# Fifteen warm-up products and two idle ones, GpSimd takes the first queries' low half, the maxima run ahead of the fourth projection, both banks of ps_m in turn, and the value bias enters at the split

### What is the reference?

```python
x = y + attn(layernorm(y))          # y: (16, 512, 128), 16 heads of 64
out = x + ffn(layernorm(x))

# attn
q, k, v = (t @ W.T + b for W, b in ((Wq, bq), (Wk, bk), (Wv, bv)))
att = softmax(q @ k.T / 8)
attn = (att @ v) @ Wo.T + bo
# ffn: 2 shared experts, and 16 routed ones of which each token takes the 4 likeliest
shared = sum(gelu(x @ up_s.T) @ down_s.T)
routed = sum(gate_e * gelu(x @ up_e.T) @ down_e.T)      # gate: top 4 of softmax(x @ router.T)
```

### Which lines change?

- 15 warm-up products of zeros in place of 19, and two more after the first transposes.
- The first projections and maxima are put in another order: `queries_scores(0, 0)` goes ahead of the fourth projection, and the second product for the values goes behind the last maxima's scores.
- ScalarE also writes the first queries in float32 to `gl`, and GpSimd computes their low half from there; VectorE no longer does.
- ScalarE rounds the fourth group of weights and the router's in step 0 instead of ahead of it.
- In ps_m, keys, queries, values and the transposed o of a step take the two banks in turn, and the waits on TensorE change with that.
- The value bias is added where the transposed o is split into halves (on ScalarE and VectorE). The 24 products `weigh_bias`, `output_bias` and the two small splits go.
- The first two chunks of the value product of step 0 move from slot 21 to slot 15.

```diff
@@ -22,7 +22,8 @@
 DH = 64
-WARM = 19
+WARM = 15
+WARM_TURNED = 2
@@ -30,20 +31,21 @@
               gates1=3, gates2=4, gates3=10, gates4=11, x1=0, stats0=1, stats1=2, stats2=6, ln=0,
-              ln_lo=0, diff=0, bias=0, small=10, gate_lo=2)
+              ln_lo=0, diff=0, small=10, gate_lo=2)
...
 DVE_FIRST = dict(q_lo=14, k_step=15, k_lo=None, v=None)
-PE_FIRST_FILL = (2, 3)
+PE_FIRST_FILL = (0, 2)
 ACT_FIRST_V = 4
+ACT_FIRST_W = 9
 DVE_FIRST_V = {1: (0, 1), 3: (2, 3)}
-PE_FIRST_PV = {21: (0, 1), 24: (2, 3)}
+PE_FIRST_PV = {15: (0, 1), 24: (2, 3)}
 PE_SECOND_V = 5
...
 DVE_SECOND_K_LO = 3
-POOL_FIRST_W_LO = 1
+POOL_FIRST_W_LO = 3
@@ -174,6 +172,10 @@
+        def v_bias(x):
+            col = 2 * PAIRS + x % PAIRS
+            return b_col[:, col:col + 1]
+
         def high(t):
@@ -188,7 +190,7 @@
         def proj_bank(x, which):
-            return (ps_s, ps_o, ps_m)[x][:, which, :] if x < 3 else ps_m[:, 0, :]
+            return (ps_s, ps_o)[x][:, which, :] if x < 2 else ps_m[:, 1 if x == 3 else (x + which) % 2, :]
@@ -201,7 +203,10 @@
         def wo_bank(x):
-            return ps_m[:, x == X - 1, :]
+            return ps_m[:, x == X - 2, :]
+
+        def turn_bank(x):
+            return ps_m[:, x % 2 if x > 0 else 1, :]
@@ -216,7 +221,7 @@
                 return (ps_m if kc < 2 else ps_z)[:, kc % 2, :]
-            return ps_m[:, 1, :]
+            return ps_m[:, kc % 2 if (g, kc) != (1, 1) else 0, :]
@@ -282,21 +287,29 @@
-            def first_keys(x):
+            def first_steps(x):
                 pool.wait_ge(S["k_in"], x + 1)
                 nc.gpsimd.tensor_tensor(blocks(x, NB, NB - 1), blocks(x, 0, NB - 1), blocks(x, 1, NB - 1),
                                         ALU.subtract).then_inc(S["kstep_ok"], 1)
+
+            def first_keys_lo(x):
                 pool.wait_ge(S["kstep_ok"], x + 1)
                 nc.gpsimd.tensor_tensor(lows(x), blocks(x, NB - 1, NB), high(blocks(x, NB - 1, NB)), ALU.subtract).then_inc(S["klo_ok"], 1)
-            first_keys(0)
+            first_steps(0)
+            first_keys_lo(0)
+            def first_queries_lo(x):
+                pool.wait_ge(S["qhi_ok"], x + 1)
+                nc.gpsimd.tensor_tensor(q_lo[:, x, :], gl[:, x, :], q_hi[:, x, :], ALU.subtract).then_inc(S["qlo_ok"], 1)
+
             pool.wait_ge(S["first_q"], 1)
+            first_queries_lo(0)
+            pool.wait_ge(S["first_q"], 2)
             nc.gpsimd.tensor_copy(q_hi[:, 1, :], gl[:, 1, :]).then_inc(S["qhi_ok"], 1)
-            first_keys(1)
-            pool.wait_ge(S["qhi_ok"], 2)
-            pool.wait_ge(S["qlo_ok"], 1)
-            nc.gpsimd.tensor_tensor(q_lo[:, 1, :], gl[:, 1, :], q_hi[:, 1, :], ALU.subtract).then_inc(S["qlo_ok"], 1)
+            first_steps(1)
             pool_weights_lo(2)
+            first_keys_lo(1)
+            first_queries_lo(1)
@@ -369,7 +382,7 @@
                     act.wait_ge(S["wo"], x // 2)
-                act.activation(oT_hi[:, x % 2, :], ps_m[:, 0, :], ACT.Copy).then_inc(S["oTh_ok"], 1)
+                act.activation(oT_hi[:, x % 2, :], turn_bank(x), ACT.Identity, bias=v_bias(x)).then_inc(S["oTh_ok"], 1)
@@ -398,9 +411,9 @@
-            def second_queries():
-                act.wait_ge(S["proj"], 4)
-                act.activation(gl[:, 1, :], proj_bank(1, 1), ACT.Identity, bias=b_col[:, 1:2]).then_inc(S["first_q"], 1)
+            def queries_in(x):
+                act.wait_ge(S["proj"], 2 * x + 2)
+                act.activation(gl[:, x, :], proj_bank(x, 1), ACT.Identity, bias=b_col[:, x:x + 1]).then_inc(S["first_q"], 1)
@@ -410,17 +423,13 @@
             queries_hi(0)
+            queries_in(0)
             keys_in(1)
-            second_queries()
+            queries_in(1)
             weights_hi(2)
...
             v_hi(0, 1)
-            weights_hi(3)
-            act.activation(bv_hi[:, :], b_col[:, 2 * PAIRS:3 * PAIRS], ACT.Copy).then_inc(S["bv_ok"], 1)
-            act.wait_ge(S["rw_in"], 16)
-            act.activation(rw_hi[:, :], rw32[:, :], ACT.Copy).then_inc(S["rw_ok"], 1)
-
             for x in range(X):
@@ -436,6 +445,10 @@
                         v_hi(0, 3)
+                    if x == 0 and at == ACT_FIRST_W:
+                        weights_hi(3)
+                        act.wait_ge(S["rw_in"], 16)
+                        act.activation(rw_hi[:, :], rw32[:, :], ACT.Copy).then_inc(S["rw_ok"], 1)
                     if x == 1 and at == ACT_SECOND_V:
@@ -604,12 +617,8 @@
                 dve.wait_ge(S["oTh_ok"], x + 1)
-                nc.vector.tensor_tensor(oT_lo[:, x % 2, :], ps_m[:, 0, :], oT_hi[:, x % 2, :], ALU.subtract).then_inc(S["oTl_ok"], 1)
-
-
-            def output_bias():
-                dve.wait_ge(S["b_turned"], 1)
-                nc.vector.tensor_tensor(b_out[:, :], ps_m[:, 1, 0:1], b_col[:, 3 * PAIRS:3 * PAIRS + 1], ALU.add).then_inc(S["b_out_ok"], 1)
+                nc.vector.scalar_tensor_tensor(out=oT_lo[:, x % 2, :], in0=turn_bank(x), scalar=v_bias(x), in1=oT_hi[:, x % 2, :],
+                                               op0=ALU.add, op1=ALU.subtract).then_inc(S["oTl_ok"], 1)
@@ -618,8 +627,7 @@
                 if x % PAIRS == BIAS_WITH:
-                    dve.wait_ge(S["b_out_ok"], 1)
-                    nc.vector.scalar_tensor_tensor(out=dst, in0=ps_m[:, 0, :], scalar=b_out[:, :], in1=dst,
+                    nc.vector.scalar_tensor_tensor(out=dst, in0=ps_m[:, 0, :], scalar=b_col[:, 3 * PAIRS:3 * PAIRS + 1], in1=dst,
                                                    op0=ALU.add, op1=ALU.add).then_inc(S["acc_ok"], 1)
@@ -638,14 +646,11 @@
             dve.wait_ge(S["b_in"], 16)
-            queries_lo(0)
...
             def small_lows():
-                dve.wait_ge(S["bv_ok"], 1)
-                nc.vector.tensor_tensor(bv_lo[:, :], b_col[:, 2 * PAIRS:3 * PAIRS], bv_hi[:, :], ALU.subtract).then_inc(S["bv_ok"], 1)
                 dve.wait_ge(S["rw_ok"], 1)
@@ -898,9 +901,9 @@
-            def turn_o():
+            def turn_o(x):
                 for t in range(NB):
-                    ins = tr(ps_m[:, 0, t * P:(t + 1) * P], o_sb[:, t, :], ident[:, :])
+                    ins = tr(turn_bank(x)[:, t * P:(t + 1) * P], o_sb[:, t, :], ident[:, :])
                 ins.then_inc(S["oT"], 1)
@@ -914,15 +917,6 @@
-            def weigh_bias():
-                pe.wait_ge(S["bv_ok"], 2)
-                for j in range(PAIRS):
-                    c, d = AT[("o", j)], ps_m[:, 1, 0:1]
-                    wait_weights(c)
-                    ins = three(d, w_hi[:, c, :], w_lo[:, c, :], bv_hi[:, j:j + 1], bv_lo[:, j:j + 1],
-                                start=j == 0, stop=j == PAIRS - 1)
-                ins.then_inc(S["b_turned"], 1)
-
             def turn_x1(b):
@@ -959,22 +953,24 @@
             ins.then_inc(S["xT"], 1)
+            keep_warm(WARM_TURNED, ps_o[:, 0, :])
             pe.wait_ge(S["xT_hi_ok"], 1)
-            for x in range(2):
-                for which in range(2):
-                    project(x, which)
+            project(0, 0)
+            project(0, 1)
+            project(1, 0)
             pe.wait_ge(S["k_in"], 1)
             pe.wait_ge(S["qhi_ok"], 1)
             queries_scores(0, 0)
-            pe.wait_ge(S["qlo_ok"], 1)
+            project(1, 1)
+            pe.wait_ge(S["first_q"], 1)
             queries_scores(0, 1)
             project_v(0, 0)
-            project_v(0, 1)
             pe.wait_ge(S["k_in"], 2)
-            pe.wait_ge(S["first_q"], 1)
+            pe.wait_ge(S["first_q"], 2)
             queries_scores(0, 2)
             pe.wait_ge(S["max_ok"], 1)
             queries_scores(0, 3)
+            project_v(0, 1)
             pe.wait_ge(S["neg_ok"], 1)
@@ -1019,7 +1015,7 @@
                     if x == 1 and at == PE_SECOND_V:
-                        pe.wait_ge(S["qlo_ok"], 3)
+                        pe.wait_ge(S["kstep_ok"], 3)
                         project_v(1, 0)
@@ -1029,38 +1025,49 @@
                     if at == place["proj_k"] and x + 2 < X:
-                        if x > 1:
-                            pe.wait_ge(*((S["acc_ok"], sums(x - 2)) if adds_up(x - 2) else (S["oTl_ok"], x - 1)))
-                        if x == 0:
-                            pe.wait_ge(S["vlo_ok"], 1)
-                        if x == 1:
-                            pe.wait_ge(S["kstep_ok"], 3)
+                        pe.wait_ge(*((S["vlo_ok"], 1) if x == 0 else (S["qlo_ok"], 3) if x == 1
+                                      else (S["vlo_ok"], 6) if x == 2 else (S["oTl_ok"], x - 1)))
+                        if x == PAIRS + 5:
+                            pe.wait_ge(S["diff_ok"], 1)
                         project(x + 2, 0)
                     if at == place["proj_q"] and x + 2 < X:
-                        pe.wait_ge(*((S["vlo_ok"], 2) if x == 0 else (S["kstep_ok"], x + 3)))
+                        if x == 0:
+                            pe.wait_ge(S["vlo_ok"], 2)
+                        elif x == 1:
```

(46 more changed lines are left out.)

### Where does the old version spend its time?

One profiled execution on the slowest core, in us unless ns is written; L12 is line 12 of the kernel. 1 busy time (PEld: TensorE's weight loads), 2 busy tenths in 40 slices (PEclk: granted clock), 3 DMA queues, 4 the chain that ended last, 5 costly groups with the idle time before them and its releaser, 6 DMA issues.

```text
span 228.6 us, 6434 instructions; the slowest of 8 cores (227.9 to 228.6 us)
## 1 busy us (share of the span) xinstructions
PE 217.2 (95%) x2660; PEld 121.6 (53%) x2660; DVE 183.2 (80%) x302; ACT 138.5 (61%) x249; POOL 174.8 (76%) x175
## 2 busy tenths in 40 slices
PE   7899899999999999999999899999998999999993
PEld 2323556555665665555656555566565557444430
DVE  3488899997998798888979998888898726597464
ACT  2597776659674777575747555866464457539430
POOL 1099799998887898889899987777778863475551
PEclk9999999999999999999999999999999999999999
DMA  6992000000000000000000000000000000000011
GB/s 131 257 296 80 0 3 6 0 4 0 3 3 0 3 3 0 3 4 0 3 0 3 3 1 3 3 0 3 1 3 3 0 3 3 0 0 4 1 46 46
DMA packets 4109, 5.28 MB, mean 23 GB/s; under 512 B 624, under 2 KB 2288, under 8 KB 4080
## 3 DMA queue, kind: packets, MB, share of 16 engines
q1 hardware_dynamic: 3808, 4.74, 7.3%
q10 hardware_dynamic: 272, 0.13, 0.2%
HBM read 4.35 MB, written 0.52 MB: 21 GB/s over the span
## 4 chain that ended last, share of the span: by engine, by line
PE 67%; DVE 21%; issue 6%; ACT 4%; POOL 1%; POOLq 0%; DVEq 0%; ACTq 0%
PE ps_s L869 15%; DVE mx L586 6%; PE ps_o L861 5%; PE ps_o L862 5%; PE ps_o L863 5%; PE ps_z L835 4%; PE ps_m L795 4%; PE ps_m L799 3%; PE ps_m L796 3%; PE ps_o L951 3%; PE ps_s L877 3%; DVE o_sb L597 3%; PE ps_m L903 3%; ACT p L435 2%; DVE q_lo L574 2%
## 5 line engine op out<-in xcount | busy, mean ns | idle before, releaser
L316 POOL TENSOR_TENSOR p_lo<-p 128x512 bf16<-128x512 f32 x126 | 133.1, 1081 | 23.3 <-ACT p L435 23.2
L435 ACT ACTIVATE p<-ps_s 128x512 f32<-128x512 f32 x128 | 69.7, 596 | 55.0 <-PE ps_s L869 29.5
L586 DVE TENSOR_REDUCE mx<-ps_z 128x2 bf16<-128x1024 f32 x60 | 73.3, 1221 | 7.4 <-PE ps_z L835 7.0
L861 PE MATMUL ps_o<-vt,p 128*128 128x65 bf16 x512 | 56.2, 193 | 0.6 <-DVE o_sb L597 0.4
L861 PEld LDWEIGHTS ps_o<-vt,p 128*128 128x128 bf16 x512 | 47.6, 97 | 16.2 <-issue 4.8
L862 PE MATMUL ps_o<-vt,p 128*128 128x64 bf16 x512 | 56.2, 195 | 0.0
L863 PE MATMUL ps_o<-vt,p_lo 128*128 128x65 bf16 x512 | 55.8, 192 | 0.0
L862 PEld LDWEIGHTS ps_o<-vt,p 128*128 128x128 bf16 x512 | 47.7, 97 | 5.7
L863 PEld LDWEIGHTS ps_o<-vt,p_lo 128*128 128x128 bf16 x512 | 47.8, 99 | 0.0
L869 PE MATMUL ps_s<-q_hi,kt 64*128 64x512 bf16 x128 | 25.0, 387 | 2.4 <-ACT p L435 1.8
L869 PE MATMUL ps_s<-q_hi,k_lo 64*128 64x512 bf16 x128 | 24.3, 376 | 0.0
(11 more groups left out here) (171 smaller groups left out, 377.8 us busy)
## 6 DMA issues: line engine op xcount, KB each, us to landing
w<-w SPq DMA_DIRECT2D x12, 256.0 KB, 7.9
x1T<-yT SPq DMA_DIRECT2D x1, 512.0 KB, 8.3
outT<-o_st SPq DMA_DIRECT2D x4, 128.0 KB, 1.8
y_tok<-y SPq DMA_DIRECT2D x1, 256.0 KB, 9.4
y_tok<-y ACTq DMA_DIRECT2D x1, 128.0 KB, 2.8
y_tok<-y SPq DMA_DIRECT2D x1, 128.0 KB, 3.4
w<-w SPq DMA_DIRECT2D x1, 128.0 KB, 7.0
b_col<-b_cols SPq DMA_DIRECT2D x1, 12.5 KB, 5.7
```

The costliest lines, as they stand in the source:

```text
L316: nc.gpsimd.tensor_tensor(p_lo[:, h, kc, :], p32[:, h, kc, :], p_hi(h, kc), ALU.subtract).then_inc(S["plo_ok"], 1)
L435: act.activation(p32[:, h, kc, :], ps_s[:, s % 2, :], ACT.Exp, scale=SCALE).then_inc(S["exp_ok"], 1)
L586: nc.vector.tensor_reduce(mx[:, x % 2, :, t], max_banks(x, t)[:, :, :], AX.X, ALU.max).then_inc(S["max_ok"], 1)
L861: mm(d, ph, vh, start=(kc == 0 and t == 0), stop=False, skip_group_check=True)
```

### What were the times without the change?

| | us |
|---|---|
| median of three runs | 230.35 (229.97 to 230.39) |
| profiled execution | 230.43 |
| its span on the slowest core | 228.6 |
| TensorE busy | 217.2 (95%) |
| VectorE busy | 183.2 (80%) |
| GpSimd busy | 174.8 (76%) |
| ScalarE busy | 138.5 (61%) |

### What was expected?

After the first microseconds TensorE was taken to bound the kernel, except in layer-norm steps, where VectorE does. Start 1.0 + bias 0.7 + banks 1.5 - splits 0.3 = 2.9 us faster: 227.5 us, between 225.7 and 229.8.

### Did it help?

Faster: a run takes 0.89% less time than it did.

The changed kernel takes 228.19 us (median of four runs, 228.05 to 228.30) against 230.23 us for the kernel before beside it: 0.9911 of the time, with an interval of 0.9898 to 0.9925, so about 2.0 us faster. The profiled execution's slowest core spans 226.5 us (before: 228.6). TensorE is busy for 216.2 us of it, VectorE for 181.0, ScalarE for 139.7 and GpSimd for 176.2.

A forecast was written before the change was run, and what follows sets the result against it.

The forecast's parts named there:

- The start: Ahead of step 0: four fewer warm-up products give about 0.8 us; the net of the start is put at 1.0 us.
- its extra 1.15 us: GpSimd's added time ahead of its first low half of exponentials, some 1.15 us, expected to be made up within step 0.
- The bias product: Step 4, which holds its 24 products, lasts 12.1 us and the next step of its kind 11.4: 0.7 us gained.
- The longer splits of o: Reading the bias lengthens ScalarE's and VectorE's splits about 0.08 us each; three or four on the chain, 0.3 us lost.
- The banks: The weight load for the queries' projection stood behind key steps 13 times, 6.7 us, mostly hidden; 1.5 us gained.
- a refilled product costs 0.1 to 0.2 us more than one in a run: In the chain of waits, the cost taken per product at the key-step waits, behind the 1.5 us gain.
- The way to the other side, a clock lost in the gap behind the transposes: With fewer zeros TensorE runs the start at half speed, 3.5 us more, giving 231 us; chance of slower 0.08.

### Why was the prediction right in sign and range, and where its terms were off?

The forecast was 227.5 us (225.7 to 229.8) as the sum of four terms; the kernel takes 228.19 us, 2.0 us faster than before for 2.9 forecast. The main causes of the gain, each timed alone in the kernel before: fewer warm-up products 0.75 us, the value bias at the split 0.7 us, the banks in turn 1.1 us. They add up to 2.5 us; the fourth part, the new order of the start, takes 0.4 us back (the whole start alone is 0.3 us faster, its warm-up part alone 0.75). This last number is the difference of two ratios that are each uncertain by 0.2 to 0.3 us, and the new order was not timed by itself. The four make 2.1 us, against the 2.0 measured.

- **The start, forecast at 1.0 us net, measured at 0.3.** The warm-up products were read rightly: four of them at full speed are 0.86 us, and with 15 alone the kernel took 229.48 us for 230.25. This is worth so much because the time is the slowest core's: in the traced execution before, TensorE's clock rose after 9 to 14 products on the eight cores, and where it rises late, the transposes wait for the zeros. With the 19 products put back into the changed kernel its quickest cores lost 0.2 us and its slowest 0.8. The step that failed is the expectation that GpSimd makes up its extra 1.15 us within step 0. It did not. In step 1 the exponentials came 1.1 us earlier than before but GpSimd's low halves only 0.56 us, and in step 2 VectorE ran into them: its subtraction for the keys' low half took 1.39 us instead of 0.90. With the start alone changed it took 1.32 us and the gain of 1.2 us shrank to 0.6, where it stayed. With the warm-up part alone both engines moved by 0.79 us, and nothing was lost.
- **The bias product, forecast at 0.7 us, was right.** Step 4 fell from 12.12 to 11.44 us. Missed was 0.3 us more in step 3: with the bias's small split gone, a subtraction on 16 elements took 0.17 us for 1.16, since it no longer fell behind one of GpSimd's instructions (with the bias moved alone step 3 gained this 0.3 us, with the banks alone nothing).
- **The longer splits of o, forecast at 0.3 us lost on the chain of the steps, cost nothing there; 0.3 us are lost in another place.** With the bias moved alone, the stretches with the layer norms changed by 0.02 us at most. That the size agrees is in part luck. Behind the last step nothing covers them: ScalarE's took 0.69 us for 0.60, VectorE's 0.75 for 0.68, and the stretch of the last GELUs 6.34 us for 6.02. The splits explain half of the 0.32; the rest I haven't traced.
- **The banks, forecast at 1.5 us as 0.1 to 0.2 in each of 13 steps, gained 1.1 us, but by another mechanism.** This is the step that fell: "a refilled product costs 0.1 to 0.2 us more than one in a run", taken as the price of waiting for the bank. The five steps from 5 to 9 took 54.13 us before and 54.14 after, and the weight loads' wait of 6.7 us for VectorE's key steps remains as 6.1 us of "issue". In the chain of waits of both kernels the first product behind such a wait takes 0.32 us and the next 0.22. The 0.1 us between them is not the wait's: it stands wherever a product of 128 rows follows one of 64 rows (0.33 us from start to start without any wait), and it is absent where a met wait stands between two products of 128 rows (0.21 us). So in the ordinary steps other banks had nothing to give. What the banks gave lies in the two layer-norm steps, where VectorE is the bound: it had waited 0.45 us (step 2) and 0.52 us (step 10) for the value product, because TensorE stood at a bank that VectorE had yet to read. In step 10 all of it counted, and more, 0.9 us; in step 2 nothing. That a sum of thirteen gains that don't exist came within 0.4 us of the 1.1 us measured is luck.
- **Why step 2 gave nothing and step 10 double:** behind that wait comes an addition on four elements, and it doesn't end until GpSimd's running instruction has ended. In step 2 it took 0.93 us for 0.31 and ended with the same low half (GpSimd's work on the exponentials) as before; in step 10 it caught the end of the one ahead, 0.33 us for 0.71. With the addition taken out of the changed kernel, steps 1 to 3 took 22.50 us for 23.21 and the kernel 0.8 us less, so this wait is shown to be on the path.
- **The way to the other side, a clock lost in the gap behind the transposes, didn't happen.** The first two projection products stand 0.21 to 0.23 us apart on all eight cores, as at full clock. Whether the two idle products were needed for it wasn't tried.

### What carries over to other kernels?

In this kernel GpSimd runs one instruction of 1.03 us after another, and VectorE's small additions and subtractions in SBUF don't end before GpSimd's running instruction does. An earlier start on VectorE then gained a whole GpSimd instruction or nothing, so keep the two engines' shifts equal, or take small operations off VectorE's chain. Before a wait of the weight loads is counted as a gain, find the same spacing of products where no wait stands: here the 0.32 us that looked like the price of a wait came from the change between products of 64 and of 128 rows, and to remove the wait gained nothing. And where the time is the slowest core's, read the start on all cores, and time its parts by repeated runs instead of by one profile.

### What did the runs show of the hardware?

- VectorE's subtraction of two SBUF operands, 512 elements wide, took 0.55 us plus what was left of GpSimd's instruction when it began: 0.15 left gave 0.70, 0.35 left gave 0.90, 0.84 left gave 1.39, and so on all eight cores of the kernels before and after, 112 times in each, within 0.01 us. The addition on four elements took 0.17 us with GpSimd idle, and otherwise 0.31, 0.33, 0.71 and 0.93 us with 0.29, 0.30, 0.68 and 0.90 us left. The statistics of the layer norm, which read SBUF too, took 0.27 or 0.28 us with anything from 0.04 to 0.85 us left. Operations that read PSUM (the maxima, the splits of queries and of o) kept their 1.22, 0.74 and 0.68 us whatever GpSimd did (in the changed kernel, where it adds the bias, the split of o keeps 0.74). The page "SBUF — State Buffer" of the Trainium skill says in its section "SBUF: two separate sides" that a VectorE operation takes the shared ports when it has two SBUF inputs or runs in a mode that uses two ports; the trace agrees for the two inputs, 1.16 us for a subtraction on 16 elements. The addition on four elements has one SBUF input and was held up too, for 0.93 us; in which mode it ran, no row tells.
- The rise of TensorE's clock under the same row of zeros fell between 3.7 and 7.1 us from the span's start over the cores of the traces with 19 products, after 6 to 14 of them. The first transposes began between 6.6 and 8.2 us, and the rise differed from core to core in one and the same run.
- A product of 128 rows started 0.31 to 0.35 us behind a pair of 512-column products of 64 rows, with a wait between them or without, and 0.21 to 0.24 us behind a 512-column product of 128 rows. A wait that had been met cost TensorE nothing that the trace shows: 0.21 us between two products of 128 rows with it and without.
